# Norms of q and k in a local-attention layer: the selector as stationary matrix

## The diff under test

`squares` now takes the selector (128x32, two columns of it not zero) as stationary matrix and the squares as moving one: one product of 512 columns per head pair, each writing its own 32 partitions of the bank. The sums so come out with positions in the free dimension. k's are clipped and rooted there, as 128x512, and spread by float32 products with a selector of 128 rows; the split into parts, the transposition and its copy go. q's are clipped into a new tile and transposed by TensorE in four pieces, and ScalarE reads its logarithm's input from there.

```diff
                 def squares(i, bank, done):
-                    for t in range(NT):
-                        for m in range(HPAIRS):
-                            mm = pe.matmul(ps[:, bank, LH * t + 2 * m:LH * t + 2 * m + 2], fx[:, m, P * t:P * (t + 1)],
-                                           k.head_sel[:, 0, 0:2], start=True, stop=True)
+                    for m in range(HPAIRS):
+                        mm = pe.matmul(ps[32 * m:32 * (m + 1), bank, :], k.head_sel[:, :], fx[:, m, :], start=True, stop=True)
                     mm.then_inc(s[done], 1)
...
-                def turn_keys(i):
-                    pe.wait_ge(s["k_split"], i + 1)
-                    for t in range(NT):
-                        mm = pe.transpose(ps[0:3 * LH, G, P * t:P * (t + 1)], flat(kt[:, t, :, :]), k.ident[:, :])
-                    mm.then_inc(s["kt_ps"], 1)
-
                 def spread_keys(i, m):
                     if m == 0:
-                        pe.wait_ge(s["kb_sb"], i + 1)
+                        pe.wait_ge(s["k_rn"], i + 1)
...
-                    pe.matmul(ps[:, G if m % 2 else H, :], k.key_sel[:, m, :], kb[:, :], start=True, stop=True).then_inc(s["bc_ps"], 1)
+                    pe.matmul(ps[:, G if m % 2 else H, :], k.key_sel[:, m, :], kr[:, :], start=True, stop=True).then_inc(s["bc_ps"], 1)
...
                     squares(i, F0, "qss_ps")
                     scores(i, 0)
+                    pe.wait_ge(s["q_clip"], i + 1)
+                    for t in range(NT):
+                        mm = pe.transpose(ps[:, F1, P * t:P * (t + 1)], qn[:, P * t:P * (t + 1)], k.ident[:, :])
+                    mm.then_inc(s["q_ps"], 1)
...
                         if t == 1:
-                            pe.wait_ge(s["sin_sb"], TILES * (i + 1))
+                            pe.wait_ge(s["q_log"], i + 1)
...
-                    act.activation(kr[:, :, :], kr[:, :, :], ACT.Ln).then_inc(s["k_log"], 1)
+                    act.activation(kr[:, :], kr[:, :], ACT.Ln).then_inc(s["k_log"], 1)
                     act.wait_ge(s["k_log"], i + 1)
-                    act.activation(kr[:, :, :], kr[:, :, :], ACT.Exp, scale=-0.5).then_inc(s["k_rn"], 1)
-
-                def key_copy(i):
-                    act.wait_ge(s["kt_ps"], i + 1)
-                    if i > 0:
-                        act.wait_ge(s["bc_ps"], HPAIRS * i)
-                    act.activation(kb[:, :], ps[0:3 * LH, G, :], ACT.Copy).then_inc(s["kb_sb"], 1)
+                    act.activation(kr[:, :], kr[:, :], ACT.Exp, scale=-0.5).then_inc(s["k_rn"], 1)
...
                 def query_root(i):
-                    act.wait_ge(s["q_clip"], i + 1)
-                    act.activation(qs[:, :, :], qs[:, :, :], ACT.Ln).then_inc(s["q_log"], 1)
+                    act.wait_ge(s["q_ps"], i + 1)
+                    act.activation(qs[:, :, :].rearrange("p t (m j) -> p t m j", j=2),
+                                   ps[:, F1, :].rearrange("p (t m r) -> p t m r", t=NT, r=32)[:, :, :, 0:2], ACT.Ln).then_inc(s["q_log"], 1)
...
                 def key_clip(i):
                     dve.wait_ge(s["kss_ps"], i + 1)
-                    dve.tensor_scalar(flat(kr[:, :, :]), ps[:, G, 0:NT * LH], 1e-24, None, ALU.max).then_inc(s["k_clip"], 1)
-
-                def key_split(i):
...
+                    dve.tensor_scalar(kr[:, :], ps[:, G, :], 1e-24, None, ALU.max).then_inc(s["k_clip"], 1)
...
                 def query_clip(i):
                     dve.wait_ge(s["qss_ps"], i + 1)
-                    dve.tensor_scalar(flat(qs[:, :, :]), ps[:, F0, 0:NT * LH], 1e-24, 1.0 / 64, ALU.max, ALU.mult).then_inc(s["q_clip"], 1)
+                    if i > 0:
+                        dve.wait_ge(s["q_ps"], i)
+                    dve.tensor_scalar(qn[:, :], ps[:, F0, :], 1e-24, 1.0 / 64, ALU.max, ALU.mult).then_inc(s["q_clip"], 1)
...
-    sel = np.zeros((P, 8, 16), np.float32)
...
+    sel = np.zeros((P, 32), np.float32)
+    keys = np.zeros((P, LH // 2, P), np.float32)
+    for j in range(2):
+        sel[LD * j:LD * (j + 1), j] = 1
         for m in range(LH // 2):
...
+            keys[32 * m + j, m, LD * j:LD * (j + 1)] = 1
```

More of the change, by code:

```diff
@@ L791, in stage_local @@
     FBANK = (F0, F1, G)
-    with ExitStack() as mem, Stage(nc, LN_SEMS + "edge folded hs_in v_ps v_sb v2_in qk_ps cos_sb sin_sb sq_sb raw_sb kss_ps k_clip k_log k_rn k_part "
-                                   "k_split kt_ps kb_sb bc_ps k_sb qss_ps q_clip q_log q_rn s_ps rowmax negmax exp_sb rowsum rowinv p_sb "
+    with ExitStack() as mem, Stage(nc, LN_SEMS + "edge folded hs_in v_ps v_sb v2_in qk_ps cos_sb sin_sb sq_sb raw_sb kss_ps k_clip k_log k_rn "
+                                   "bc_ps k_sb qss_ps q_clip q_ps q_log q_rn s_ps rowmax negmax exp_sb rowsum rowinv p_sb "
                                    "pt_ps pt_sb o_ps o_sb out_ps y_mid hs_mid mean_ps xc_sb lsq_sb var_ps var_log rstd hn_pre hn_sb ub_ps "
@@ L806, in stage_local @@
         qs, rq = sb("c_qs", [P, NT, LH]), sb("c_rq", [P, NT, LH])
-        kr, kt = sb("c_kr", [P, NT, LH]), sb("c_kt", [P, NT, 3, LH])
-        kpart = mem.enter_context(nc.sbuf_tensor("c_kpart", [P, NT, LH], BF16))
-        kb = mem.enter_context(nc.sbuf_tensor("c_kb", [3 * LH, S], BF16))
+        kr, qn = sb("c_kr", [P, S]), sb("c_qn", [P, S])
         o, hn = sb("c_o", [P, HPAIRS, S]), sb("c_hn", [P, S])
@@ L917, in piece @@
                         key_norms(i)
-                    if n == 3 and half == 0:
-                        turn_keys(i)
                     tile(i, 2 * n + half)
@@ L1094, in key_root @@
                     act.wait_ge(s["k_clip"], i + 1)
-                    act.activation(kr[:, :, :], kr[:, :, :], ACT.Ln).then_inc(s["k_log"], 1)
+                    act.activation(kr[:, :], kr[:, :], ACT.Ln).then_inc(s["k_log"], 1)
                     act.wait_ge(s["k_log"], i + 1)
-                    act.activation(kr[:, :, :], kr[:, :, :], ACT.Exp, scale=-0.5).then_inc(s["k_rn"], 1)
-                def key_copy(i):
-                    act.wait_ge(s["kt_ps"], i + 1)
-                    if i > 0:
-                        act.wait_ge(s["bc_ps"], HPAIRS * i)
-                    act.activation(kb[:, :], ps[0:3 * LH, G, :], ACT.Copy).then_inc(s["kb_sb"], 1)
+                    act.activation(kr[:, :], kr[:, :], ACT.Exp, scale=-0.5).then_inc(s["k_rn"], 1)
                 def piece(i, n, half):
-                    if n == 3 and half == 0:
-                        key_copy(i)
                     tile_square(i, 2 * n + half)
@@ L1192, in _ @@
             def _(dve):
[L1193 to L1198, removed]
                 def shift(c, done):
@@ L1241, in piece @@
                     rotate(i, 2 * n + half)
-                    if n == 2 and half == 1:
-                        key_split(i)
                     if n == 3 and half == 1:
@@ L2163, in build @@
         k.minus3 = ctx.enter_context(nc.sbuf_tensor("minus3", [6 * NS, 2 * NS], BF16))
-        k.key_sel = ctx.enter_context(nc.sbuf_tensor("key_sel", [3 * LH, LH // 2, P], BF16))
         k.band = ctx.enter_context(nc.sbuf_tensor("band", [P, NT, P], BF16))
@@ L2168, in build @@
         k.lower = sb("lower", [P, EXPERTS, EXPERTS])
-        k.head_sel = sb("head_sel", [P, 8, 16])
+        k.head_sel, k.key_sel = sb("head_sel", [P, 32]), sb("key_sel", [P, LH // 2, P])
         k.x, k.y, k.xn, k.xc, k.sq = [sb(n, [P, GROUP, S]) for n in ("x", "y", "xn", "xc", "sq")]
@@ L2187, in build @@
             band32 = bmem.enter_context(nc.sbuf_tensor("band32", [P, NT, P], F32))
-            key_sel32 = bmem.enter_context(nc.sbuf_tensor("key_sel32", [3 * LH, LH // 2, P], F32))
             with nc.Block() as block:
@@ L2195, in _ @@
                                      (mw.wout[:, :, :], w["L2_attn_W_out"].rearrange("(e p) n -> p e n", p=P)), (mw.vec[:, :], w["L2_vec"]),
-                                     (k.head_sel[:, :, :], w["head_sel"]), (band32[:, :, :], w["band"]), (key_sel32[:, :, :], w["key_sel"])):
+                                     (k.head_sel[:, :], w["head_sel"]), (band32[:, :, :], w["band"]), (k.key_sel[:, :, :], w["key_sel"])):
                         sp.dma_start(dst, src).then_inc(s["wts"], 16)
@@ L2235, in _ @@
                     dve.tensor_copy(k.band[:, :, :], band32[:, :, :]).then_inc(s["a_exp"], 1)
-                    dve.tensor_copy(k.key_sel[:, :, :], key_sel32[:, :, :]).then_inc(s["a_exp"], 1)
                     dve.wait_ge(s["sel"], 4)
@@ L2241, in _ @@
                         dve.tensor_scalar(mw.diag[:, e, :], k.ident[:, :], mw.cols[:, 1, e:e + 1], None, ALU.mult).then_inc(s["a_exp"], 1)
-                    dve.wait_ge(s["a_exp"], 7 + ET)
+                    dve.wait_ge(s["a_exp"], 6 + ET)
         with nc.Fori(0, BATCH // GROUP) as g:
@@ L2288, in head_selectors @@
 def head_selectors():
-    sel = np.zeros((P, 8, 16), np.float32)
[L2291 to L2295, removed]
+    sel = np.zeros((P, 32), np.float32)
+    keys = np.zeros((P, LH // 2, P), np.float32)
+    for j in range(2):
```

(4 more changed lines are left out.)

## The computation

```python
def l2norm(t):
    return t / jnp.clip(jnp.linalg.norm(t, axis=-1, keepdims=True), 1e-12)

def _layer(x, wqkv, qs, ksc, wo, lg, lb, w1, b1, w2, b2):
    h = shift_token(x)
    q, k, v = jnp.split(h @ wqkv, 3, axis=-1)
    ...                                   # to 8 heads of 64
    q = l2norm(q) * qs
    k = l2norm(k) * ksc
    q, k = rotary_xpos(q, k)
    o = local_attention(q, k, v)          # softmax over a window
    x = x + o @ wo
    ...                                   # shift, layernorm, gated feed-forward
```

## Baseline

| | us |
|---|---|
| median of 3 runs (4123.36 to 4132.89) | 4125.56 |
| the profiled execution, its time | 4120.47 |
| the profiled execution, its span | 4118.9 |
| busy TensorE (PE) | 3491.0 (85%) |
| busy TensorE weight load (PEld) | 1521.2 (37%) |
| busy VectorE (DVE) | 2634.2 (64%) |
| busy ScalarE (ACT) | 2036.1 (49%) |
| busy GpSimd (POOL) | 1674.7 (41%) |
| granted clock of TensorE, mean, full speed = 1 | 0.934 |

### Profiler output for the unedited kernel

One profiled execution on the slowest core, in us unless ns is written; L12 is line 12 of the kernel. 1 busy time (PEld: TensorE's weight loads), 2 busy tenths in 40 slices (PEclk: granted clock), 3 DMA queues, 4 the chain that ended last, 5 costly groups with the idle time before them and its releaser, 6 DMA issues. The chain is left out here.

```text
span 4118.9 us, 37254 instructions
## 1 busy us (share of the span) xinstructions
PE 3491.0 (85%) x12292; PEld 1521.2 (37%) x12324; DVE 2634.2 (64%) x3344; ACT 2036.1 (49%) x3557; POOL 1674.7 (41%) x840
## 2 busy tenths in 40 slices
PE   7988996776898899677778999999999997689599
PEld 3433443443343344344423333333333332233233
DVE  4444663443444466344339999999999999545444
ACT  4513552332452355233258777777777776422322
POOL 0002442221000144312129898898888898100000
PEclk9999997887999999878789999999999999989899
DMA  2002000000100200000000000000000000200200
GB/s 63 1 0 72 1 1 10 10 10 10 55 1 0 72 1 1 10 10 10 10 16 0 1 1 0 1 1 0 0 1 1 0 1 6 81 0 0 81 0 5
DMA packets 72084, 55.60 MB, mean 13 GB/s; under 512 B 31220, under 2 KB 61252, under 8 KB 71132
## 3 DMA queue, kind: packets, MB, share of 16 engines
q1 hardware_dynamic: 71900, 53.31, 4.7%
HBM read 42.81 MB, written 3.15 MB: 11 GB/s over the span
## 5 line engine op out<-in xcount | busy, mean ns | idle before, releaser
L1430 POOL TENSOR_TENSOR m_bx<-m_bb,m_dx 128x1024 f32<-128x1024 f32 x384 | 901.3, 2361 | 139.6 <-DVE m_h L1881 121.7
L1881 DVE TENSOR_TENSOR_SCAN m_h<-ps,m_bx 128x512 f32<-128x512 f32 x768 | 895.5, 1207 | 12.4 <-ACT ps L1747 9.7
L1576 PE MATMUL ps<-m_h,ident 128*128 128x512 f32 x1536 | 722.6, 592 | 2.9 <-DVE m_h L1887 2.9
L536 POOL TENSOR_TENSOR s_p<-s_p,s_ri 128x1024 f32<-128x1024 f32 x128 | 242.2, 1893 | 943.4 <-DVE s_ri L711 943.4
L1747 ACT ACTIVATE ps<-m_dl,mw_a 128x512 f32<-128x512 f32 x768 | 520.1, 690 | 178.2 <-DVE m_h L1881 176.2
L1887 DVE TENSOR_TENSOR m_h<-m_h,ps 128x1024 f32<-128x1024 f32 x384 | 468.5, 1220 | 11.6
L1576 PEld LDWEIGHTS ps<-m_h,ident 128*128 128x128 f32 x1536 | 292.7, 191 | 256.3 <-issue 236.1
L1532 PE MATMUL ps<-m_parts,sel 96*128 96x512 bf16 x768 | 288.3, 385 | 104.9 <-DVE m_h L1887 94.1
L456 ACT ACTIVATE fsg<-ps,fba 128x512 f32<-128x512 f32 x128 | 87.9, 687 | 293.6 <-PE ps L427 293.6
L1737 ACT ACTIVATE m_bb<-ps 128x512 f32<-128x512 f32 x384 | 225.7, 588 | 1.8 <-PE ps L1532 1.2
L471 DVE SCALAR_TENSOR_TENSOR fsg<-ps,fbb,fsg 128x512 f32<-128x512 f32 x128 | 96.1, 751 | 192.2 <-ACT fsg L456 192.2
(11 more groups left out here) (370 smaller groups left out, 6103.6 us busy)
## 6 DMA issues: line engine op xcount, KB each, us to landing
c_v<-c_v SPq DMA_DIRECT2D x8, 512.0 KB, 4.7
fwa<-in_L_wa SPq DMA_DIRECT2D x16, 256.0 KB
fwb<-in_L_wb SPq DMA_DIRECT2D x16, 256.0 KB
fwc<-in_L_ffn_w SPq DMA_DIRECT2D x16, 256.0 KB
c_v<-c_v SPq DMA_DIRECT2D x8, 384.0 KB, 5.8
ewa<-in_L_ffn_W SPq DMA_DIRECT2D x16, 128.0 KB, 2.6
ewb<-in_L_ffn_W SPq DMA_DIRECT2D x16, 128.0 KB, 2.7
ewc<-in_L_ffn_W SPq DMA_DIRECT2D x16, 128.0 KB, 2.7
```

The lines of the kernel that those rows point to most:

```text
L536: pool.tensor_tensor(pr[:, n % RING, :, :], pr[:, n % RING, :, :], ri[:, n % RING, :, None].to_broadcast([P, 2, S]), ALU.mult).then_inc(s[ ...
L1430: pool.tensor_tensor(m.bx[:, u % DEEP, :, :], m.bb[:, u % DEEP, None, :].to_broadcast([P, ET, S]), m.dx[:, u // NS % 2, :, :], ALU.mult).t ...
L1576: mm = pe.matmul(ps[:, BANK_Y + e, :], k.ident[:, :], m.hh[:, u % RING, e, :], start=False, stop=(u % NS == NS - 1))
L1881: dve.tensor_tensor_scan(m.hh[:, u % RING, e, :], ps[:, BANK_DA + e, :], m.bx[:, u % DEEP, e, :], 0.0, ALU.mult, ALU.add).then_inc(s["h_sb ...
```

## Forecast, written ahead of the run

TensorE was taken to set the local stage's pace, the squares block being its worst stretch. The terms -71 - 21 - 35 + 18 sum to -109 us, so 4016 us, range 3965 to 4078 us.

## On the chip

Change in run time: -2.6%.

| | before | after |
|---|---|---|
| median, us (lowest to highest) | 4125.56 (4123.36 to 4132.89) | 4017.27 (4015.33 to 4024.04) |
| profiled execution, its time, us | 4120.47 | 4024.04 |
| its span, us | 4118.9 | 4022.4 |
| local stage in it, two passes, us | 404.33 + 406.81 | 346.69 + 347.72 |
| mean granted clock in it | 0.934 | 0.943 |

The ratio is 0.9737, with a 95% interval of 0.9711 to 0.9763: 108 us less by the medians, and 4016 us was predicted.

A forecast was written before the change was run, and what follows sets the result against it.

The forecast's parts named there:

- The column groups overlap, so that a block takes 1.5 us, 71 us saved.: Squares blocks, local stage: four float32 products on separate 32-column groups overlap, 1.5 us a block; 95 - 24 = 71 us saved.
- The old squares pull the clock down; 56 us if it holds, of which 35 us were counted because of other lulls.: Projections and output product behind the squares: at held clock 7 us x 8 = 56 us saved; 35 us counted.
- The turn of k's norms, with the wait for their split into three parts, goes and saves 2.7 us an item, 21 us.: TensorE's 3.39 us split wait and 0.61 us work go, some 1.3 us waiting stays: 2.7 x 8 = 21 us saved.
- The float32 spread costs 12 us.: Spreading k's norms: four products of about 1.0 us instead of 0.38 us, partly hidden behind DVE's scaling: +12 us.
- Turning q's norms costs 6 us.: q's norms, now turned by TensorE in the local stage: adds +6 us.
- The wider clips and roots fall into idle time.: Norms in the local stage: wider clips, logarithms and exponentials fall into idle time, with no time counted for them.

## Looking back

### Why the prediction was right

The main cause of the gain is the form of the squares block. The old block of 16 products, each with a load of 128 columns for two columns streamed, took 4.06 us at full clock and 6.99 us at half; four products of 512 columns on 32 columns of the array each take 1.06 us. VectorE's waits for the sums fell from 95.3 to 19.0 us, 76 of the 116.7 us that the local stage lost. By the starts of TensorE's products 75 us were lost in the blocks, 43 us between k's block and q's, and 11 us behind q's up to the end of the output product, while the heads' further work took 12 us more. With only the old block cut to a quarter, the stage lost 79 us; with the old products put back beside the new ones, it was 96 us longer than in the changed kernel. Not all of the 76 us are form: with the old products put back, q's block took 4.0 us on average for them, not 6.99 us, so some 24 us (8 x 3.0) go to the clock at which q's blocks ran.

The steps, one by one:

- *The column groups overlap, so that a block takes 1.5 us, 71 us saved.* Right: it took 1.06 us, 76 us saved. Made to use all 128 columns, so in series, the same four products took 3.70 us, 3.5 times as long. The Trainium skill ("TensorEngine Tiling (Array Packing)", "Performance Considerations") advises, for a small free dimension of the moving operand, to swap the two operands and to tile the columns. The trace agrees: the old form took 4.06 us, the swapped and tiled one 1.06 us.
- *The old squares pull the clock down; 56 us if it holds, of which 35 us were counted because of other lulls.* The mechanism is shown, the size came out, but the source was too narrow. Dense products of the same length (4.50 us a block) left the next projection at 1.13 us, while the old products slowed it to 2.08 us. By the timelines, work around the blocks that ran at the higher clock became some 47 us shorter, and the heads' further work, at a lower one, 12 us longer: 34 or 35 us net, an estimate from the stretches of both kernels less the terms below. The squares alone bring less: with only the old block cut to a quarter, the work around the blocks became 22 us shorter and the heads' 12 us longer. Of the rest, 9 us came with the wait for the split of k's norms, behind which the projection took 1.92 us, and 1.02 us once the split was one copy; how the remainder divides was not tried. The Trainium skill ("TensorE: Matmul & The Clock Gate", "HAM oscillation — how this bites in real kernels") tells of a clock that falls again at each wait of a loop for its data. The trace agrees in kind: that wait was 3.38 us, and behind it the projection ran at half speed.
- *The turn of k's norms, with the wait for their split into three parts, goes and saves 2.7 us an item, 21 us.* Right for the turn itself: the wait ahead of the next projection is 1.50 us instead of 3.39 us, 15 us in eight items, and the turn's work of 0.45 to 0.82 us is gone, 5 us. What the prediction had not put on it is the clock: replacing the split by one copy, in the kernel with a quarter of the old products, made the stretches between the blocks 24 us shorter, 15 us of them the wait and 9 us the work behind it at the higher clock. The prediction had named the squares alone as the cause of the slow projections.
- *The float32 spread costs 12 us.* Less: the spread takes 4.06 us an item instead of 2.96 us, 9 us in all. And it gives something back: with a sparse bfloat16 spread in the changed kernel the clock fell ahead of q's block, which then took 1.94 us in six of eight items, so that 6 us won between the blocks were lost again in and behind q's.
- *Turning q's norms costs 6 us.* About 4 us: 0.51 us between the turn's start and the output product's, in eight items. This was read from the trace and not tried alone.
- *The wider clips and roots fall into idle time.* Right as far as the trace shows: no wait of TensorE is put down to k's root in the changed kernel, and 0.5 us in all to q's logarithm.

The sum came within 2 us of the measured median, in part by luck. In the local stage 116.7 us were saved, not 109 us. The 35 us for the clock had no working behind them but the remark on other lulls, and they fit because the 12 us that the heads' further work lost again stand against more won around the blocks. And the profiled execution of the changed kernel shows 20.2 us more in the other stages, where the clock lies a little lower (0.95 against 0.97 ahead of the first pass); if the local stage is as long in the other executions, the medians leave 8 us for this. The prediction had no term for that. In the profile of the kernel with the series products those stages ahead take 634.25 us instead of 643.71 us, so the change needn't bring it; what sets it was not tried and stays open.

### What to carry to other kernels

Sums over partitions for a few columns are better done with the small selector as stationary matrix and the wide data streaming, one column group for each independent sum: the block fell from 4.06 to 1.06 us. Price a sparse stretch of TensorE by the work behind it too: here one stretch of few columns and one wait for another engine each made the next projection take 2 us instead of 1.1 us. When several such stretches stand close together, each holds the clock down by itself: here the short block alone left the fall at the split's wait, and without the split the sparse spread still slowed q's block. And look past the stretch that was mended: the heads' further work, unchanged, took 12 us more, at a granted clock of 0.87 instead of 0.97 in the second item.

### What the runs showed of the hardware

- Length alone did not lower the clock: 4.50 us of 512-column products were followed by a projection of 1.13 us, and about 4.3 us of two-column products by four products at half speed and then one of 2.08 us.
- Denser work was paid in part by what followed it. With the squares' products in series, 2.6 us longer a block, the stage's granted clock was 0.91 and 0.90 against 0.89 and 0.88, and the stage grew by 29 us instead of 42 us. The other way round, the change took 129 us from the blocks and the work around them, and the heads' unchanged work then took 12 us more.
- Products of 128 x 32 on four column groups ran beside each other almost fully: 1.06 us for the four products that took 3.70 us in series.
